# Key sums of an attention block in one part of four 32-column tiles

## The edit

Both query halves' key sums are made in one part, at the end of block 0 of the next pair, by four matmuls with 32 columns of ones into 32 partitions each, where there were two parts of two matmuls with 64 columns. The sums and the undivided outputs get a second buffer by the parity of the pair. The chain behind them (copy, transfer to columns, reciprocal, transfers back, division, split into high and low parts) is gone through once for both halves, with the copy in block 0, the reciprocal in block 1, and the divisions in block 3. On VectorE, the copy of the group's mean and the two small operations behind it (`spreads`) stand ahead of the low half of the queries in block 2, not behind it.

```diff
-            def key_totals(t, qh, maxes_before):
+            def key_totals(t, par, maxes_before):
                 pe.wait_ge(s_maxed, maxes_before)
-                pe.wait_ge(s_pool, t.at(14, 7 * qh + 14))
-                for h in range(2):
-                    mm = pe.matmul(maxes[D * h : D * h + D, 0, :], ones[:], key_sums[qh][:, h, :], start=True, stop=True)
+                pe.wait_ge(s_pool, t.at(14, 21))
+                for row in range(4):
+                    qh, h = divmod(row, 2)
+                    mm = pe.matmul(maxes[ROW * row : ROW * row + ROW, 0, :], ones[:], key_sums[par][qh][:, h, :], start=True, stop=True)
                 mm.then_inc(s_z, 1)
...
# TensorE, in a pair
-                        if b == 2 and before:
-                            pe.wait_ge(s_zrow, t.at(2))
+                        if b == 1 and before:
+                            pe.wait_ge(s_zrow, t.at(1))
...
-                        if b == 6:
-                            pe.wait_ge(s_zrow, t.at(2, 1))
...
-                    if b == 1 and before:
-                        key_totals(t - 1, 1, n + 2)
-                    if b == 5:
-                        key_totals(t, 0, n + 2 if measured else t.at(2 * LT, 2 * LT))
+                    if b == 0 and before:
+                        key_totals(t - 1, 1 - par, n + 2)
...
# ScalarE, in a pair
                     if b == 0 and before:
+                        total_rows(t - 1)
+                    if b == 3 and before:
                         output_high(t - 1, 0)
-                    if b == 1 and before:
-                        total_rows(t - 1, 1)
                     if b == 4 and before:
                         output_high(t - 1, 1)
-                    if b == 5:
-                        total_rows(t, 0)
...
# VectorE, in a pair
-                        if e == 0 and b == 3 and before:
-                            inverses(t - 1, 1)
-                        if e == 0 and b == 7:
-                            inverses(t, 0)
+                    if b == 1 and before:
+                        inverses(t - 1)
...
+                    if norm and b == 2:
+                        spreads(t + AHEAD)
...
                     if norm:
-                        if b == 2:
-                            spreads(t + AHEAD)
...
# GpSimd, in a pair
-                        if b == 0:
-                            divide(t - 1, 0)
-                        if b == 1:
-                            output_low(t - 1, 0)
-                        if b == 4:
-                            divide(t - 1, 1)
-                        if b == 5:
-                            output_low(t - 1, 1)
+                        for qh in range(2):
+                            if b == 3:
+                                divide(t - 1, qh)
+                            if b == 4:
+                                output_low(t - 1, qh)
```

More of the change, by code:

```diff
@@ L71, in build_attention_block @@
     BLOCKS = 8
+    ROW = 32
     K0, K1, Q0, Q1, V0, V1, O0, O1 = range(8)
@@ L80, in build_attention_block @@
     value_rows = nc.dram_tensor("value_rows", [2, C], F32, kind="Internal").ap()
-    inverse_sums = [nc.dram_tensor(f"inverse_sums{i}", [2, HALF], F32, kind="Internal").ap() for i in range(2)]
+    inverse_sums = nc.dram_tensor("inverse_sums", [4, HALF], F32, kind="Internal").ap()
     with ExitStack() as ctx:
@@ L112, in build_attention_block @@
         prob = [prob_all[:, i] for i in range(SLOTS)]
[L113 to L117, removed]
+        key_sums_all = sb("key_sums_all", [P, 4, 2, HALF])
+        key_sums = [[key_sums_all[:, 2 * par + i] for i in range(2)] for par in range(2)]
+        z_rows = sb("z_rows", [P, HALF])
+        z_cols = sb("z_cols", [P, 4, QT])
+        z_inv = sb("z_inv", [P, 4, QT])
         denom = [sb(f"denom{i}", [P, HALF]) for i in range(2)]
-        o_raw = [sb(f"o_raw{i}", [P, HALF]) for i in range(2)]
+        o_raw = [[sb(f"o_raw{par}{i}", [P, HALF]) for i in range(2)] for par in range(2)]
         ident = sb("ident", [P, P])
         group_mean = sb("group_mean", [P, P])
-        ones = sb("ones", [P, D])
+        ones = sb("ones", [P, 32])
         neg_max = [sb(f"neg_max{i}", [P, 2, QT, 2]) for i in range(2)]
@@ L160, in x_home @@
             return home.rearrange("p a l -> p (a l)").bitcast(F32)
-        rows = key_sums_all[:].rearrange("p i h l -> p (i h l)").rearrange("p (r c) -> p r c", r=4)
+        rows = key_sums_all[:, 0:2].rearrange("p i h l -> p (i h l)").rearrange("p (r c) -> p r c", r=4)
         NORM_W, NORM_B, V_BIAS, V_SCALE = range(4)
@@ L218, in build_attention_block @@
         s_zrow = sem("s_zrow")
-        s_zcols = sems("s_zcols")
+        s_zcols = sem("s_zcols")
         s_zinv = sem("s_zinv")
-        s_zdram = sems("s_zdram")
-        s_denom = sems("s_denom")
+        s_zdram = sem("s_zdram")
+        s_denom = sem("s_denom")
         s_oraw = sem("s_oraw")
@@ L304, in max_rows, with sum_columns, denominators @@
                     sp.dma_start(m_rows[D * h : D * h + 1, cols], neg_cols[qh][:, h, :]).then_inc(s_mrows[qh], 16)
-            def sum_columns(t, qh):
-                wait_passed(s_zrow, t.at(2, qh + 1))
-                for h in range(2):
[L310 to L320, removed]
+            def sum_columns(t):
+                wait_passed(s_zrow, t.at(1, 1))
+                for row in range(4):
+                    sp.dma_start(z_cols[:, row, :], z_rows[ROW * row : ROW * row + 1, :]).then_inc(s_zcols, 16)
+            def denominators(t):
+                wait_passed(s_zinv, t.at(1, 1))
+                wait_passed(s_denom, t.at(64, 64))
+                sp.dma_start(inverse_sums.rearrange("h (p j) -> p h j", j=QT), z_inv[:]).then_inc(s_zdram, 16)
+                wait_passed(s_omul, t.at(2, 2))
+                wait_passed(s_zdram, t.at(16, 32))
+                for row in range(4):
+                    qh, h = divmod(row, 2)
+                    sp.dma_start(denom[qh][D * h : D * h + D, :], inverse_sums[row : row + 1, :].to_broadcast([D, HALF])).then_inc(s_denom, 16)
             def load_residual(o):
@@ L338, in pair @@
                 if before:
-                    sum_columns(t - 1, 1)
+                    sum_columns(t - 1)
+                if before:
+                    denominators(t - 1)
                 max_rows(t, 1)
-                if before:
-                    denominators(t - 1, 1)
                 if proj:
                     load_residual(t - PAIRS)
-                sum_columns(t, 0)
                 if qkv:
                     max_rows(t + 1, 0)
-                denominators(t, 0)
                 if proj:
@@ L353, in flush @@
                 last = Step(None, T - 1)
-                sum_columns(last, 1)
-                denominators(last, 1)
+                sum_columns(last)
+                denominators(last)
                 for k in range(T - PAIRS, T):
@@ L556, in flush @@
                     values(last, 1, u)
-                pe.wait_ge(s_zrow, 2 * T - 1)
+                pe.wait_ge(s_zrow, T - 1)
                 key_totals(last, 1, 2 * LT * T)
@@ L627, in output, with total_rows @@
                 act.wait_ge(s_pv, t.at(2 * LT, SLOTS + LT * (qh + 1)))
[L628 to L634, removed]
+                if t.loop is not None or t.k > 0:
+                    act.wait_ge(s_olo, t.at(2, qh - 1))
+                act.activation(o_raw[t.k % 2][qh][:], pv[:], ACT.Copy).then_inc(s_oraw, 1)
+            def total_rows(t):
+                act.wait_ge(s_z, t.at(1, 3))
+                act.wait_ge(s_zcols, t.at(64, 64))
+                act.activation(z_rows[:], maxes[:, 0, :], ACT.Copy).then_inc(s_zrow, 1)
             def output_high(t, qh):
                 act.wait_ge(s_omul, t.at(2, qh + 3))
-                act.activation(o_hi[:, t.k % (2 * PAIRS), qh * HALF : (qh + 1) * HALF], o_raw[qh][:], ACT.Copy).then_inc(s_ohi, 1)
+                act.activation(o_hi[:, t.k % (2 * PAIRS), qh * HALF : (qh + 1) * HALF], o_raw[t.k % 2][qh][:], ACT.Copy).then_inc(s_ohi, 1)
             for use, (target, group) in enumerate(FIRST):
@@ L658, in pair @@
                     if b == 0 and before:
+                        total_rows(t - 1)
+                    if b == 3 and before:
                         output_high(t - 1, 0)
-                    if b == 1 and before:
-                        total_rows(t - 1, 1)
-                    if b == 4 and before:
                         output_high(t - 1, 1)
-                    if b == 5:
-                        total_rows(t, 0)
                     if b in (4, 5) and proj:
@@ L673, in flush @@
                 output(last, 1)
-                total_rows(last, 1)
+                total_rows(last)
                 for qh in range(2):
@@ L741, in normalise @@
                 dve.tensor_scalar(x_tile, x_tile, g_mean[:, i : i + 1], rstd[:, i : i + 1], ALU.subtract, ALU.mult).then_inc(s_xnorm, 1)
-            fold_scratch = (denom[0][:], denom[1][:], o_raw[0][:], o_raw[1][:])
```

(24 more changed lines are left out.)

## The computation

```python
xn = group_norm(x, groups=32) * norm_w + norm_b            # x: (16, 512, 32, 32)
q, k, v = heads(einsum('oc,bcl->bol', qkv_w, xn) + qkv_b)   # 8 heads, 1024 x 64 each
attn = softmax(einsum('bnqd,bnkd->bnqk', q, k) * 64 ** -0.5)
h = einsum('bnqk,bnkd->bnqd', attn, v)
y = einsum('oc,bcl->bol', proj_w, channels(h)) + proj_b + x
```

## Where the time went without the edit

| | us |
|---|---|
| median of three runs | 3831.5 (3830.36 to 3832.78) |
| the profiled execution | 3831.18 |
| its span in the trace | 3829.4 |
| TensorE busy (matmul) | 3684.0 (96%) |
| GpSimd busy | 2601.5 (68%) |
| VectorE busy | 1879.4 (49%) |
| ScalarE busy | 1821.5 (48%) |

### Profiler output for the unedited kernel

One profiled execution on the slowest core, in us unless ns is written; L12 is line 12 of the kernel. 1 busy time (PEld: TensorE's weight loads), 2 busy tenths in 40 slices (PEclk: granted clock), 3 DMA queues, 4 the chain that ended last, 5 costly groups with the idle time before them and its releaser, 6 DMA issues.

```text
span 3829.4 us, 70040 instructions
## 1 busy us (share of the span) xinstructions
PE 3684.0 (96%) x25900; PEld 1580.9 (41%) x25900; DVE 1879.4 (49%) x2252; ACT 1821.5 (48%) x2257; POOL 2601.5 (68%) x1279
## 2 busy tenths in 40 slices
PE   1999999999999999999999999999999999999997
PEld 1444444444344344444444344444444444444442
DVE  7555544544544544544544544444544544454441
ACT  1355445444444444444554444444454554454443
POOL 1477776776776776766767767776777677676664
PEclk9999999999999999999999999999999999999998
DMA  2000111111111111111111111111111111111012
GB/s 89 15 18 27 37 45 32 37 41 37 37 40 37 38 39 39 37 33 45 37 32 45 38 32 45 37 32 46 37 32 41 42 32 41 42 32 34 26 26 72
DMA packets 181603, 145.95 MB, mean 38 GB/s; under 512 B 121056, under 2 KB 121312, under 8 KB 181216
## 3 DMA queue, kind: packets, MB, share of 16 engines
q1 hardware_dynamic: 181216, 140.99, 12.4%
HBM read 106.05 MB, written 34.08 MB: 37 GB/s over the span
## 4 chain that ended last, share of the span: by engine, by line
PE 89%; DVE 3%; ACT 3%; issue 2%; POOL 2%; DMA 1%; SPq 0%; DVEq 0%; POOLq 0%; ACTq 0%
PE pv L477 21%; PE side L396 9%; PE side L398 8%; PE side L397 8%; PE maxes L443 7%; PE score L459 5%; PE score L465 5%; PE score L461 5%; PE score L463 5%; PE side L408 3%; PE maxes L486 3%; PE side L410 3%; PE side L409 3%; ACT q_hi L600 1%; POOL key_sums_all L939 1%
## 5 line engine op out<-in xcount | busy, mean ns | idle before, releaser
L939 POOL TENSOR_TENSOR key_sums_all<-key_sums_all,prob_all 128x1024 f32<-128x1024 f32 x768 | 1809.9, 2357 | 824.4 <-ACT prob_all L624 787.0
L837 DVE TENSOR_REDUCE neg_max<-maxes 128x2 f32<-128x1024 f32 x1018 | 1247.0, 1225 | 995.0 <-PE maxes L443 992.1
L624 ACT ACTIVATE prob_all<-score,exp_bias 128x1024 f32<-128x1024 f32 x1024 | 1084.5, 1111 | 1045.8 <-PE score L465 1045.7
L477 PE MATMUL pv<-prob_all,v 128*64 128x512 f32 x4096 | 986.9, 603 | 4.1 <-ACT o_raw L629 4.1
L936 POOL TENSOR_TENSOR key_sums_all<-prob_all 128x1024 f32<-128x1024 f32 x128 | 301.2, 2353 | 316.0 <-ACT prob_all L624 316.0
L477 PEld LDWEIGHTS pv<-prob_all,v 128*64 128x64 f32 x4096 | 259.9, 136 | 464.1 <-issue 445.8
L443 PE MATMUL maxes<-k_hi,q_hi 64*128 64x512 f16 x2036 | 403.4, 392 | 40.6 <-DVE g_mean L720 23.7
L459 PE MATMUL score<-q_hi,k_hi 64*128 64x512 f16 x2048 | 390.9, 377 | 0.1
L463 PE MATMUL score<-q_hi,k_lo 64*128 64x512 f16 x2048 | 390.9, 377 | 0.0
L461 PE MATMUL score<-q_lo,k_hi 64*128 64x512 f16 x2048 | 390.9, 377 | 0.0
L465 PE MATMUL score<-m_rows,m_weights 64*128 64x512 f16 x2048 | 390.8, 377 | 0.0
(11 more groups left out here) (113 smaller groups left out, 3821.0 us busy)
## 6 DMA issues: line engine op xcount, KB each, us to landing
denom<-inverse_sums SPq DMA_DIRECT2D x256, 128.0 KB, 3.0
x_res<-in_x SPq DMA_DIRECT2D x128, 256.0 KB, 3.2
out_y<-y_tile SPq DMA_DIRECT2D x128, 256.0 KB, 2.8
x_norm<-in_x SPq DMA_DIRECT2D x58, 512.0 KB, 3.5
m_rows<-neg_cols SPq DMA_DIRECT2D x256, 1.0 KB, 2.0
z_cols<-z_rows SPq DMA_DIRECT2D x256, 2.0 KB, 2.0
prob_all<-in_L_conv_qkv_w SPq DMA_DIRECT2D x3, 1024.0 KB, 12.3
o_hi<-in_x SPq DMA_DIRECT2D x4, 512.0 KB, 5.2
```

The costliest lines, as they stand in the source:

```text
L477: mm = pe.matmul(pv[D * h : D * h + D, :], v[par][:, kt, D * h : D * h + D], prob[u % SLOTS][:, h, :], start=(kt == 0), stop=(kt == LT - 1))
L624: act.activation(prob[u % SLOTS], score[u % 2][:], ACT.Exp, bias=exp_bias[:, 0:1], scale=SCALE).then_inc(s_exp, 1)
L837: dve.tensor_reduce(neg_max[qh][:, :, j, kh], bank[:], AX_X, ALU.max, negate=True).then_inc(s_maxed, 1)
L939: pool.tensor_tensor(acc, acc, prob[u % SLOTS], ALU.add).then_inc(s_pool, 1)
```

## Expected

The prediction took TensorE's unbroken matmuls to bound the kernel where the change acts. Key sums, the mean's copy and the end chain gave 3831.5 - 48 - 24 + 4 = 3763.5 us; it predicted 3764, range 3742 to 3800 eight times in ten.

## Timing with the edit

Faster: a run takes 0.82% less time than it did.

The changed kernel took 3800.6 us in the median of 6 runs (3798.8 to 3802.1), the kernel before 3832.2 us in 6 runs on the same chip: a ratio of 0.9918, 95% interval 0.9905 to 0.9930, 31.6 us less. The forecast was 3764 us, with a range of 3742 to 3800: a gain of 68 us, where 31.6 us came.

The account below looks back on a forecast made before the run.

Parts of the forecast that it names:

- Matmul time taken out comes off the end one for one, as long as no other engine is made late: TensorE where the change acts: matmul time and waits removed shorten the kernel one for one, unless another engine is made late.
- GpSimd's additions run 0.6 us over the end of a block: Start of the next pair: GpSimd's last addition ends 0.6 us in, the sums come 5 us in, so no wait.
- The four narrow tiles run side by side and save 48 us: Key sums: one part of four 32-column tiles replaces two parts, saving 0.76 us in each of 64 pairs, 48 us.
- The copy of the group's mean gives 24 us: VectorE's copy, moved ahead of the queries' low half: nearly all of TensorE's 23.7 us wait for it goes.
- The longer chain at the end costs about 4 us: Very end of the kernel: the chain for both halves adds about 4 us.
- ScalarE waits about 1 us for the divisions, and the next block absorbs it: Block 3: ScalarE waits an estimated 1 us for the divisions, absorbed by the next block's 6.85 us.

## Looking back

### Why the prediction was wrong: a wait that the removed work had covered

The main cause: the change took 0.86 us of key-sum matmuls out of block 5 of each pair, and those matmuls had been covering VectorE, which between block 5's last reduction and block 6's first one has the low half of the keys (0.75 us) and the normalising of the next image's tile (2.0 us) to do. The rows point to GpSimd's additions of the exponentials as the reason for its length: in all 58 pairs, with the change and without it, it ended 0.55 us after these did, and in a run that put it where GpSimd was idle it took 0.80 us. TensorE now reaches block 6 earlier, and its second row maximum starts 2.84 us after the first instead of 2.08 us (1.97 us with no wait at all). In 58 pairs the 0.76 us come to 44 us, nearly all that the key sums had saved. With that normalising moved ahead of the low half, into a time when VectorE is idle, the changed kernel took 3750.8 us instead of 3800.6 us. With the key sums of the kernel before moved from block 5 to block 6 and the narrow tiles left out, the same wait appeared there, and it took 3894 us instead of 3834.

What the runs do not separate is the part of GpSimd's additions. By an estimate from the rows, a normalising of 0.80 us begun at 2093.76 would have ended at 2094.56, and the reduction usually begins 0.44 us after the row maximum that it reads, here at 2094.57: so without the additions beside it the lost matmuls would hardly have been missed. No run tried that alone.

Point by point:

- *Matmul time taken out comes off the end one for one, as long as no other engine is made late.* This is the step that failed. The condition was right and was looked into for GpSimd and ScalarE, but not for VectorE in block 5, the block that lost the work: its wait stood in the sum at nothing and was worth 44 us. The forecast knew that GpSimd's additions run 0.6 us over the end of a block, but asked only whether the key sums wait for them, and not what VectorE does beside them. What the cover is worth was shown from both sides: 0.86 us of matmuls put back into block 5 cost 7 us, and 57 us once the normalising had been moved.
- *The four narrow tiles run side by side and save 48 us.* Right. A part takes 0.99 us, and two of them 1.86 us; two parts of 0.85 us against 0.99 us save 0.71 us in 63 pairs, 45 us.
- *The copy of the group's mean gives 24 us.* The mechanism was right, the size too small: alone it took the kernel from 3832.8 to 3798.7 us, 34 us. The forecast took the 23.7 us that the profile booked to that wait. The distance between the starts of the matmuls on either side, 2.43 us instead of 1.87, gives 32 us. These 10 us more hid a part of the miss.
- *The longer chain at the end costs about 4 us.* A little more: the last wait for GpSimd is 18.5 us instead of 12.2, 6 us.
- *ScalarE waits about 1 us for the divisions, and the next block absorbs it.* It was absorbed, though it was about 2 us: in one pair of the changed kernel's trace the exponentials of the block behind the divisions began 3.37 us after that block's first row maximum, where 1.39 us is usual, and those of the next block after 1.39 us again. One wait of 5.7 us for the exponentials is all that TensorE has, in the last pair.

Sum with the sizes that were measured: 3832 - 34 - 45 + 44 + 6 = 3803 us, beside 3800.6 measured. The change without the new place of the copy took 3834.3 us against 3832.8 (ratio 1.0003, 0.9993 to 1.0012), and the copy alone 3798.7 us: on the clock the whole gain is the copy's, and the key sums gained and lost the same.

GpSimd's merged divisions are not the cause. The wait came in the kernel before too, which has its own divisions, when only the place of the key sums was changed; and the normalising did not wait for 1/std when it was moved ahead.

### What to carry to other kernels

When work is taken out of a stage that an engine bounds, list what the other engines do between the same two hand-overs in that very stage, and compare with its new length: here a block of 6.85 us, with 0.86 us gone, no longer held VectorE's row of low half, normalising and reduction. Take the lengths from that stage: the same normalising takes 0.80 us beside an idle GpSimd and 2.0 us beside its additions. To price a wait on TensorE, take the distance between the starts of the matmuls on both sides and subtract that of a block without the wait; the idle column reads lower. And before giving a saving up, look for the item of the now late engine that can go into its own idle time: here a move of two lines was worth 50 us.

### What the runs showed of the hardware

- A wait on TensorE cost more than the idle time ahead of it in the trace: 0.87 us for an idle of 0.70, and 0.56 us for one of 0.50. The matmul records of 0.38 us ahead of the first of these waits follow each other every 0.215 us, so 0.165 us of each normally overlaps the next; ahead of the second wait stand value products that take 1.94 us, and the next matmul normally starts after 1.87 us, an overlap of 0.07 us. Behind a wait this overlap is lost, and it makes up the two differences of 0.17 and 0.06 us.
- The same normalising of 128x1024 float32 values on VectorE took 0.80 us in the median in block 4, with GpSimd idle, and 2.02 us in block 5, where GpSimd was adding. In block 5 it began at 2093.76, GpSimd's two additions ended at 2095.23 (2090.44 + 4.79), and it ended at 2095.78, 0.55 us later; in the kernel before it ended at 2058.05, and GpSimd's additions, from 2052.69 for 4.80 us, at 2057.49, again 0.56 us earlier. It looks as if VectorE was held until GpSimd let go. Put ahead of the low half, it began 0.37 us after the first of the two additions (at 2006.18), and then the two took 5.12 us and not 4.79, as if the second was held in its turn. The Trainium skill, "SBUF — State Buffer", section "Who interferes with whom", has the rule: a copy or tensor-scalar operation in a 2-port mode and a GpSimd operation exclude each other, and whichever comes second is blocked. The traces agree on the blocking; that the normalising runs in a 2-port mode no run here shows. Whether the wait in block 6 would have come without this blocking was not tried by itself; the normalising took 2.54 us ahead of the low half, and the wait was gone all the same.
- Four 32-column tiles with float32 operands from 128 partitions each ran together as two 64-column tiles do: 0.82 to 0.84 us for each further part of four, by the clock.
